# Layer 1 of a fused convolution kernel: POOL's work on VectorE, row normalisation on ScalarE, a new order on every engine, shared PSUM banks, and the next image's statistics

## The chip, the cores and the metric

One core of a Trainium2 chip runs the whole program: eight images of 64 channels and 256x256 pixels, in f32. The metric is the time of one execution on the device, in microseconds (us); 0.2% of it (62 us) is about what a measurement can tell from no change.

## The reference, cut to what matters

```python
x = x + L0(gn(x))            # layer 0: 1x1 conv, silu, three depthwise convs, 1x1 conv, gates
x = x + L1(gn(x))            # layer 1
def gn(v):                   # 32 groups: two channels each, over the whole image
    return (v - mean) / sqrt(var + 1e-5)
def L1(x):                   # E = 76 channels in each of q, k, v, v_value
    hidden = einsum('bchw,oc->bohw', x, w_hidden)          # 64 -> 4E
    hdw = depthwise_conv3x3(hidden, w_dw)
    q, k, v, v_value = split(hdw, 4)
    qf, kf, vf = rfft2(8x8 patches of q), of k, of v * fft_param   # tiny parts replaced by 1e-10
    qk = qf * kf;  out1 = irfft2(|vf| * exp(i (arg qf - arg kf)))
    out2 = irfft2(|qk| * exp(i arg vf)); out3 = irfft2(|qk| * exp(i (arg qf - arg kf)))
    cat = concat(v_value * layernorm(out_j), j = 1..3)     # over the E channels
    return einsum('bchw,oc->bohw', cat, w_proj)            # 3E -> 64
```

## The kernel before, in words

Five streams of instructions (PE, VectorE = DVE, ScalarE = ACT, POOL, and SyncE for the DMAs) run in the order in which they are written; semaphores tie them together. An outer loop goes over the eight images. For one image the stages follow each other: statistics of x, the mix (layer 0's convolutions, 64 units of two row pairs), the gates and a second group norm, the residual (x read again, the result x1 stored to HBM), then layer 1. At the image's end SyncE waits until its last output is stored, and raises `image_done`, on which every engine waits.

**Statistics.** `load_x` fetches x in 16 chunks of 1 MB (two DMAs each) into the big tile `img`; DVE takes `bn_stats` of four units per chunk (L1022), then `group_norm` gives mean and rstd, with which the mix begins (L1035).

**Layer 1** runs 128 steps per image, 1024 in all; a step is a block of eight rows by 64 columns, cut into four pixel groups q = 0..3 of 128 pixels. The helper `bodies` calls a function `layer1(m, s, g)` on each engine once per step, and each engine works on several steps at once:
- PE: the inverse transform of step m-3 (`idft`, GR and GI, L586, L587), the fused 1x1 and 3x3 convolution of step m (`conv`: per q, three products with WA, L604, one with WB over all 128 rows, L605, and one over rows 0 to 63, L606), transposes of `cat` of step m-4 (L627), the forward transform of step m (`dft`, six products with FR and FI, L614), the projection of step m-4 (`project`, L636).
- ACT: empties PSUM (`evacuate` into `hdw` L765, transposed `cat` L810, spectra into `spec` L819) and does relu thresholds, squares, logarithms, roots.
- DVE: the rows' normalisation for the convolution (`normalise_rows`, L1244, in three of four steps), the residual (L1234), the amplitudes (`spectra`, L1173 to L1186), `deviations` (L1198, L1200), `normalised` (L1223), `guard` (L1149), `crossed` (L1159 to L1165), `variances` (L1205, L1208).
- POOL: gate by v_value (L880, three products), norms (L887), sums of logarithms (L891, L893), v times its parameter (L897).

PSUM has eight banks: conv uses banks 0 and 1 in turn, the transposes, spectra and projection share 2 to 4, the inverse transforms have 5 to 7. An f32 matmul shows as two records (passes) in the profile. What sets the order is the order in which each engine's function is written, and the waits:

```python
for k in range(6):                                          # dft, on PE
    if 6 * t + k >= 3:
        pe.wait_ge(ft_done, b * USES + use(n, t, k) - 2)    # the bank's last user is emptied
```

## Time and profile before

| | |
|---|---|
| median of three runs | 31206.0 us (31203.82 to 31209.47) |
| the profiled execution | 31272.32 us, its span 31270.7 us |
| busy: PE, DVE, ACT, POOL | 89%, 82%, 54%, 39% of the span |
| mean granted TensorE clock | 0.952 of full speed |

The profile is of one execution. Times in its rows are us from the span's start, durations us or, as a mean of one instruction, ns. Line numbers (L604) are those of the kernel before. A busy share over the whole span is an average over stages with different limits, so the stages are read one by one.

### The profile page before, as it was taken

Reading aid. Unit: us, or ns where it says so; the run is one execution under the profiler, and the core shown is the slowest. Engines: PE = TensorE matmul, PEld = TensorE weight load, DVE = VectorE, ACT = ScalarE, POOL = GpSimd, SP = SyncE. Lnnn points to the kernel's source line nnn. Section 1 sums busy time; section 2 is a strip of 40 time slices with the busy share of each in tenths; the row PEclk is TensorE's granted clock in tenths of the full one; section 3 lists DMA queues with packets and bytes.
Section 4 is the critical chain, followed back from the end, with each engine's and each line's share of the span. In section 5 each row is a group of like instructions: output and inputs, shape, how many; then the busy total and the mean of one; then the engine's idle time right before and its main releaser. Section 6 shows DMA issues by size and latency. Waiting matters only on the chain.

```text
span 31270.7 us, 398411 instructions
## 1 busy us (share of the span) xinstructions
PE 27707.1 (89%) x108858; PEld 16166.8 (52%) x108858; DVE 25719.3 (82%) x38255; ACT 16897.8 (54%) x33368; POOL 12122.9 (39%) x8196
## 2 busy tenths in 40 slices
PE   7799987999879998799987999879998799987999
PEld 3455534555345554455544555445554455544555
DVE  7688876888778887788877888778887788877888
ACT  4455554555555555555554555545555555554555
POOL 1344413444134441344414444144441444414444
PEclk9899988999889998899988999989999899998999
DMA  1211112111121111211112111121111211112111
GB/s 25 67 37 37 34 23 67 36 37 34 25 69 37 35 32 24 69 37 37 31 24 69 37 37 31 24 69 37 37 31 23 70 36 37 33 22 70 37 37 31
DMA packets 1035091, 1236.21 MB, mean 40 GB/s; under 512 B 47658, under 2 KB 966806, under 8 KB 966934
## 3 DMA queue, kind: packets, MB, share of 16 engines
q1 hardware_dynamic: 1033623, 1222.66, 16.8%
q14 instruction: 1282, 10.50, 0.1%
q8 instruction: 186, 3.05, 0.0%
HBM read 951.54 MB, written 270.86 MB: 39 GB/s over the span
## 4 chain that ended last, share of the span: by engine, by line
issue 45%; PE 27%; POOL 18%; ACT 4%; DMA 3%; SPq 1%; DVE 1%; ACTq 1%; POOLq 1%; DVEq 0%
PE psum L604 9%; POOL arena L880 5%; POOL arena L887 5%; PE psum L606 4%; POOL arena L897 3%; PE psum L605 3%; PE psum L614 3%; PE psum L586 2%; DMA x_scratch<-arena 2%; POOL arena L893 2%; PE psum L636 2%; PE psum L587 2%; ACT arena L813 2%; POOL arena L891 2%; POOL arena L848 2%
## 5 line engine op out<-in xcount | busy, mean ns | idle before, releaser
L880 POOL TENSOR_TENSOR arena<-arena 128x304 f32<-128x304 f32 x3072 | 4271.3, 1415 | 9865.8 <-ACT arena L795 9865.8
L604 PE MATMUL psum<-WA,arena 128*128 128x304 f32 x24576 | 7294.8, 433 | 194.6 <-DVE arena L1244 194.6
L765 ACT ACTIVATE arena<-psum 128x304 f32<-128x304 f32 x4096 | 1737.6, 424 | 8637.7 <-PE psum L606 8637.7
L604 PEld LDWEIGHTS psum<-WA,arena 128*128 128x128 f32 x24576 | 4421.3, 190 | 2683.7 <-issue 1469.2
L1058 DVE SCALAR_TENSOR_TENSOR arena<-arena,tap_w 128x512 f32<-128x512 f32 x4096 | 3094.7, 756 | 145.4
L606 PE MATMUL psum<-WB,arena 64*128 64x304 f32 x8192 | 3180.3, 468 | 0.0
L605 PE MATMUL psum<-WB,arena 128*128 128x304 f32 x8192 | 2767.6, 419 | 0.0
L614 PE MATMUL psum<-arena,FI 128*80 128x304 f32 x6144 | 2138.3, 430 | 609.1 <-ACT arena L819 609.1
L848 POOL TENSOR_TENSOR arena<-arena 128x512 f32<-128x512 f32 x512 | 652.5, 1274 | 5122.7 <-ACT arena L703 5122.7
L819 ACT ACTIVATE arena<-psum 80x304 f32<-80x304 f32 x6144 | 2342.0, 415 | 407.9 <-PE psum L614 218.2
L1149 DVE SCALAR_TENSOR_TENSOR arena<-arena 80x1216 f32<-80x1216 f32 (+1 forms) x2048 | 2480.0, 1251 | 41.4 <-ACT arena L776 41.4
L887 POOL TENSOR_TENSOR arena<-arena 80x912 f32<-80x912 f32 x1024 | 2413.6, 2357 | 173.5 <-ACT arena L802 173.3
L1244 DVE TENSOR_SCALAR arena<-arena,cols 64x2048 f32<-64x2048 f32 (+1 forms) x768 | 1728.0, 2252 | 877.2 <-DMA arena<-x_scratch 868.9
L586 PE MATMUL psum<-arena,GR 80*128 80x304 f32 x6144 | 2209.0, 441 | 26.8 <-issue 26.8
L897 POOL TENSOR_TENSOR arena<-arena,param 80x608 f32<-80x608 f32 x1024 | 1831.6, 1789 | 931.1 <-ACT arena L819 930.6
L614 PE MATMUL psum<-arena,FR 128*80 128x304 f32 x6144 | 2115.5, 426 | 18.3 <-ACT arena L765 18.3
L587 PE MATMUL psum<-arena,GI 80*128 80x304 f32 x6144 | 2102.5, 424 | 0.0
L683 ACT ACTIVATE arena<-psum,cols 64x512 f32<-64x512 f32 (+1 forms) x3312 | 2078.3, 650 | 32.2
L606 PEld LDWEIGHTS psum<-WB,arena 64*128 64x128 f32 x8192 | 1206.7, 185 | 1688.5 <-issue 1688.5
L1159 DVE TENSOR_TENSOR arena<-arena 80x1216 f32<-80x1216 f32 x1024 | 2075.2, 2027 | 0.0
L479 PE MATMUL psum<-cols,consts 128*128 128x1 f32 x128 | 37.5, 362 | 2142.1 <-DVE cols L998 2084.8
L1234 DVE TENSOR_TENSOR arena<-arena,psum 128x256 f32<-128x256 f32 x1024 | 430.5, 420 | 1765.3 <-PE psum L636 1748.9
(162 smaller groups left out, 51735.8 us busy)
## 6 DMA issues: line engine op xcount, KB each, us to landing
arena<-x_scratch SPq DMA_DIRECT2D x1024, 512.0 KB, 8.2
arena<-in_x SPq DMA_DIRECT2D x512, 512.0 KB, 6.8
x_scratch<-arena SPq DMA_DIRECT2D x256, 512.0 KB, 6.9
arena<-x_scratch SPq DMA_DIRECT2D x512, 256.0 KB, 4.0
out<-arena SPq DMA_DIRECT2D x512, 256.0 KB, 3.3
arena<-band_scratch SPq DMA_DIRECT2D x8, 1344.0 KB, 6.3
band_scratch<-arena SPq DMA_DIRECT2D x1, 1344.0 KB, 4.8
x_scratch<-padrow SPq DMA_DIRECT2D x16, 64.0 KB, 2.0
```

The costliest lines, as they stand in the source:

```text
L586: mm(o, GR[:, :], z[:, 0, :], start=True, stop=False)
L587: mm(o, GI[:, :], z[:, 1, :], start=False, stop=True).then_inc(idft_done, 1)
L604: mm(o, pixels(2, 0, dx), WA[:, dx, :], start=(dx == 0), stop=False)
L605: mm(o, pixels(2, 1, 0), WB[:, 0, :], start=False, stop=False)
L606: mm(o, pixels(1, 1, 2), WB[0:64, 1, :], start=False, stop=True).then_inc(conv_done, 1)
L614: mm(psum[0:NF2, 2 + k % 3, 0:SBN], (FR, FI)[k % 2][:, :], hdw[:, t % 4, :, (k // 2) * E:(k // 2) * E + E], start=True, stop=True).then_in ...
L819: fn(spec[:, s % 2, c, :], psum[0:NF2, 2 + c % 3, 0:SBN], ACT.Copy).then_inc(ft_done, 1)
L880: last = tt(dev[:, (s - 3) % 2, j], dev[:, (s - 3) % 2, j], hdw[:, (s - 3) % 4, :, 3 * E:E4], ALU.mult)
L887: tt(n2[:, :, :], sv[:, :, 0, :], sv[:, :, 1, :], ALU.add).then_inc(n2_done, 1)
L897: tt(v, v, param[:, :].unsqueeze(1).to_broadcast([NF2, 2 * BLK, E]), ALU.mult).then_inc(vpar_done, 1)
L1058: i = v.scalar_tensor_tensor(o, rows, tap_w[:, k:k + 1], o, ALU.mult, ALU.add)
L1149: v.scalar_tensor_tensor(z, over[:, k0:k1, :].rearrange(flat), THR, z, ALU.subtract, ALU.min).then_inc(done, 1)
```

## The change

- **POOL does nothing in layer 1.** Its products and sums go to DVE (`v_times_param`, `norms`, `log_sums`, `gated`); v's two spectra are no longer copied by ACT, but multiplied out of PSUM by DVE into a tile of their own, `vspec`, four steps deep. `cross` is four deep too, `n2` and `root` two.
- **The rows' normalisation** goes from DVE to ACT, as an activation with scale rstd and bias -mean * rstd (`shift`).
- **New order** in ACT's and DVE's `layer1`.
- **PSUM**: the four pixel groups use banks 0, 1, 4, 0; dft uses 4, 3, 2 twice; the transposes 2, 3, 1; the projection 4. `conv` now works on pairs of q: full products of both, then the two half products together, one on rows 0 to 63, the other on rows 64 to 127 (WB's tap is stored in both halves).
- **Statistics of the next image**: during layer 1, SyncE fetches the next image's chunks one at a time into `xnext`, and DVE takes one `bn_stats` in every second step. For the first image a loop ahead of all does it, one chunk after the other. The load into `img` goes on during the mix, seven units ahead.

```diff
-        spec = carve(NF2, 2 * 6 * SBN).rearrange("p (k a n) -> p k a n", k=2, a=6)
+        spec = carve(NF2, 2 * 4 * SBN).rearrange("p (k a n) -> p k a n", k=2, a=4)
+        vspec = carve(NF2, 4 * 2 * SBN).rearrange("p (k a n) -> p k a n", k=4, a=2)
...
-        cross = carve(NF2, 2 * 2 * SBN).rearrange("p (k a n) -> p k a n", k=2, a=2)
-        n2 = carve(NF2, 3 * SBN).rearrange("p (a n) -> p a n", a=3)
+        cross = carve(NF2, 4 * 2 * SBN).rearrange("p (k a n) -> p k a n", k=4, a=2)
+        n2 = carve(NF2, 2 * 3 * SBN).rearrange("p (k a n) -> p k a n", k=2, a=3)
...
+        xnext = carve(128, 2048)
...
+        conv_bank = (0, 1, 4, 0)
+        dft_bank = (4, 3, 2, 4, 3, 2)
+        cat_bank = (2, 3, 1)
...
+            def load_next(image, j):
+                xn = x_in[image].rearrange("o c (i q) w -> (o q) c i w", q=2)
+                for q in range(2):
+                    sp.dma_start(pairs(xnext[64 * q:64 * q + 64, :]),
...
+            with sp.Fori(0, N_CHUNKS) as j:
+                sp.wait_ge(xnext_stats, j * 4)
+                load_next(slice(0, 1), j)
...
+                for k in range(2):
+                    load_x(k, k)
+                with sp.Fori(1, N_CHUNKS // 2) as i:
+                    for k in range(2):
+                        sp.wait_ge(y_done, b * UNITS + i * 8 + (4 * k - 7))
...
+                load_next(following, 0)
+                for j in (1, 2):
+                    sp.wait_ge(yp_done, b * PROWS + j)
+                    load_rows(j)
+                with sp.Fori(1, PROWS // 2 - 1) as i:
+                    sp.wait_ge(xnext_stats, b * UNITS + i * 4 + UNITS)
+                    load_next(following, i)
                     for k in range(2):
...
-                def conv(n, t, row):
+                def conv(n, t, row, pair):
...
+                        if q == 2 and 1 <= t:
+                            pe.wait_ge(ft_done, b * EMPTIED + out_(n - 1, t - 1, 3) + 1)
...
+                        if q == 3:
+                            pe.wait_ge(hdw_done, b * 4 * NSB + 4 * n + 1)
                         for dx in range(3):
-                            mm(o, pixels(2, 0, dx), WA[:, dx, :], start=(dx == 0), stop=False)
-                        mm(o, pixels(2, 1, 0), WB[:, 0, :], start=False, stop=False)
-                        mm(o, pixels(1, 1, 2), WB[0:64, 1, :], start=False, stop=True).then_inc(conv_done, 1)
+                            mm(o, pixels(q, slice(0, 128), 0, dx), WA[:, dx, :], start=(dx == 0), stop=False)
...
+                    for h in range(2):
+                        rows = slice(64 * h, 64 * h + 64)
+                        mm(psum[:, conv_bank[2 * pair + h], 0:E4], pixels(2 * pair + h, rows, 1, 2 - h), WB[rows, 1, :],
+                           start=False, stop=True).then_inc(conv_done, 1)
...
                     pe.wait_ge(hdw_done, b * 4 * NSB + 4 * n + 4)
                     for k in range(6):
-                        if 6 * t + k >= 3:
-                            pe.wait_ge(ft_done, b * USES + use(n, t, k) - 2)
-                        mm(psum[0:NF2, 2 + k % 3, 0:SBN], (FR, FI)[k % 2][:, :],
+                        if k == 0:
+                            pe.wait_ge(hdw_done, b * 4 * NSB + 4 * n + 3)
+                        if k in (1, 2) and t >= 4:
+                            pe.wait_ge(ft_done, b * EMPTIED + tout(n, t, 2 - k) + 1)
+                        if k in (1, 2) and 1 <= t < 4:
+                            pe.wait_ge(vft_done, b * 2 * NSB + 2 * n - 2 + k)
+                        if k >= 3:
...
+                def normalise_rows(row, k, part):
...
+                    p0, p1, a, w0 = ((0, 128, 0, 1), (0, 64, 1, 1), (64, 128, 1, 0))[part]
+                    i = fn(ynorm[p0:p1, k, a, w0:w0 + W, :].rearrange("p w r -> p r w"), xraw[p0:p1, a],
+                           ACT.Identity, bias=shift[p0:p1], scale=cols[p0:p1, 23:24])
...
+                def spectrum(n, t):
+                    if t >= 2:
+                        act.wait_ge(prod_done, b * NSB + n - 1)
+                    for c in range(4):
+                        act.wait_ge(dft_done, b * USES + use(n, t, c) + 1)
+                        fn(spec[:, t % 2, c, :], psum[0:NF2, dft_bank[c], 0:SBN], ACT.Copy).then_inc(ft_done, 1)
...
                 def layer1(m, s, g):
...
+                        thresholds(m - 1, s - 1)
+                    if 4 <= s < NSB + 4:
+                        rstds(m - 4, s - 4)
+                    if 2 <= s < NSB + 2:
+                        roots(m - 2, s - 2)
+                    if new:
+                        spectrum_squares(m - 1, s - 1)
+                    if old:
+                        copy_vv(m - 3, s - 3)
+                        deviation_squares(m - 3, s - 3)
+                    if s == 0:
+                        for part in range(3):
+                            normalise_rows(0, 0, part)
                     if s < NSB:
                         evacuate(m, s, 0)
...
+                    if new:
+                        logs(m - 1, s - 1)
+                    if s % SBROW >= 1 and s < NSB - SBROW:
+                        row = m // SBROW if isinstance(m, int) else g * 2 + (s % LBODY) // SBROW
+                        normalise_rows(row + 1, (s // SBROW + 1) % 2, s % SBROW - 1)
                     if s < NSB:
                         evacuate(m, s, 2)
...
+                        transposed(m, s)
                     if s < NSB:
...
-                        fn(root, lsum, ACT.Exp, scale=-0.5).then_inc(root_done, 1)
...
+                def v_times_param(n, t):
+                    if t >= 4:
+                        dve.wait_ge(outs_done, b * NSB + n - 3)
+                    for c in (4, 5):
+                        dve.wait_ge(dft_done, b * USES + use(n, t, c) + 1)
+                        v.tensor_tensor(vspec[:, t % 4, c - 4, :].rearrange("p (b e) -> p b e", e=E),
+                                        psum[0:NF2, dft_bank[c], 0:SBN].rearrange("p (b e) -> p b e", e=E),
...
+                def norms(n, t):
+                    dve.wait_ge(sq_done, b * NSB + n + 1)
+                    sv = squares.rearrange("p (a c) n -> p a c n", c=2)
+                    v.tensor_tensor(n2[:, t % 2], sv[:, :, 0, :], sv[:, :, 1, :], ALU.add).then_inc(n2_done, 1)
...
+                def log_sums(n, t):
+                    dve.wait_ge(ln_done, b * NSB + n + 1)
...
+                def gated(n, t):
+                    dve.wait_ge(dsq_done, b * 3 * NSB + 3 * n + 3)
+                    for j in range(3):
+                        last = v.tensor_tensor(dev[:, t % 2, j], dev[:, t % 2, j], hdw[:, t % 4, :, 3 * E:E4],
...
                     if 1 <= s < NSB + 1:
                         guard(m - 1, s - 1)
                         crossed(m - 1, s - 1)
+                    if s >= 5:
+                        residual1(m - 5, s - 5, (m - 5) // 8 + 1 if isinstance(m, int) else g + (s % LBODY >= 5))
                     if 3 <= s < NSB + 3:
+                        deviations(m - 3, s - 3)
+                    if 1 <= s < NSB + 1:
+                        norms(m - 1, s - 1)
+                    if 4 <= s < NSB + 4:
+                        normalised(m - 4, s - 4)
+                    if 2 <= s < NSB + 2:
+                        spectra(m - 2, s - 2)
+                    if 1 <= s < NSB + 1:
+                        log_sums(m - 1, s - 1)
+                    if 3 <= s < NSB + 3:
+                        gated(m - 3, s - 3)
                         variances(m - 3, s - 3)
+                    if s < NSB:
+                        v_times_param(m, s)
+                    if s < NSB and s % 2 == 0:
+                        chunk = m // 8 if isinstance(m, int) else g
+                        next_stats(chunk, s % 8 // 2, b * 512 + chunk * 32 + 544)
```

The instruction streams show the move. First PE, from the end of the inverse transform to the first transposes, one step of the loop; names in brackets are the semaphores waited for. Before:

```order
L606 MATMUL psum<-WB,arena 128x304
L596 REGISTER_ALU
L604 MATMUL psum<-WA,arena 128x304 [waits hdw_evacuated]
L604 MATMUL psum<-WA,arena 128x304 x2
L605 MATMUL psum<-WB,arena 128x304
L606 MATMUL psum<-WB,arena 128x304
L596 REGISTER_ALU
L604 MATMUL psum<-WA,arena 128x304 [waits hdw_evacuated]
L604 MATMUL psum<-WA,arena 128x304 x2
L605 MATMUL psum<-WB,arena 128x304
L606 MATMUL psum<-WB,arena 128x304
L624 REGISTER_ALU [waits residual_added,vv_in_cat,cat_done]
```

After, the same place (L655, L656, L660 and L691 are the new lines of L604, L605, L606 and L627):

```order
L655 MATMUL psum<-WA,arena 128x304 x2
L656 MATMUL psum<-WB,arena 128x304
L660 MATMUL psum<-WB,arena 128x304 x2
L649 REGISTER_ALU
L655 MATMUL psum<-WA,arena 128x304 [waits dft_evacuated]
L655 MATMUL psum<-WA,arena 128x304 x2
L656 MATMUL psum<-WB,arena 128x304
L653 REGISTER_ALU
L655 MATMUL psum<-WA,arena 128x304 [waits hdw_evacuated]
L655 MATMUL psum<-WA,arena 128x304 x2
L656 MATMUL psum<-WB,arena 128x304
L660 MATMUL psum<-WB,arena 128x304 x2
```

The half products, one after each q before, now stand two by two (L660 x2), and a third q waits for spectra and for the first q's evacuation.

Second ACT, from the last evacuation of a step to the first thresholds of the next. Before:

```order
L765 ACTIVATE arena<-psum 128x304 [waits conv_done]
L807 ISA
L810 ACTIVATE arena<-psum 128x512 [waits proj_done,dft_done]
L807 ISA
L810 ACTIVATE arena<-psum 128x512 [waits dft_done]
L807 ISA
L810 ACTIVATE arena<-psum 48x512 [waits dft_done]
L813 ACTIVATE arena<-arena 80x912 [waits norms2_done]
L816 REGISTER_ALU
L818 ISA [waits outs_done]
L819 ACTIVATE arena<-psum 80x304 [waits dft_done]
```

After (L845, L901, L908, L852 are the new lines of L765, L810, L819, L776):

```order
L845 ACTIVATE arena<-psum 128x304 [waits conv_done]
L898 REGISTER_ALU
L901 ACTIVATE arena<-psum 128x512 [waits proj_done,dft_done]
L898 REGISTER_ALU
L901 ACTIVATE arena<-psum 128x512 [waits dft_done]
L898 REGISTER_ALU
L901 ACTIVATE arena<-psum 48x512 [waits dft_done]
L907 REGISTER_ALU [waits cross_products]
L908 ACTIVATE arena<-psum 80x304 [waits dft_done]
L907 REGISTER_ALU
L908 ACTIVATE arena<-psum 80x304 [waits dft_done]
```

The logarithms (L813) no longer stand between the transposed copies and the spectra's copies, and behind four copies in place of six the thresholds come at once.

Third the end of a step on DVE, where POOL's work now stands. After:

```order
L1295 TENSOR_TENSOR arena<-arena 80x304 [waits reciprocal_root,norm_logs]
L1297 TENSOR_TENSOR arena<-arena 80x304 [waits norm_logs_two]
L1303 TENSOR_TENSOR arena<-arena 128x304 [waits ln_devsq]
L1303 TENSOR_TENSOR arena<-arena 128x304 x2
L1321 TENSOR_REDUCE arena<-arena 128x12 [waits ln_devsq]
L1323 ISA
L1324 TENSOR_SCALAR arena<-arena 128x12 [waits ln_var]
L1278 ISA
L1280 ISA [waits outs_done]
L1281 TENSOR_TENSOR arena<-psum,param 80x304 [waits dft_done]
```

L1297 is the second sum of logarithms, L1303 the gate, L1281 v times its parameter; before they stood on POOL as L893, L880 and L897.

## Rows read from the trace of the kernel before

**Rows 1.** The page, busy time of each engine (share of the span), instructions.

```profile
PE 27707.1 (89%) x108858; PEld 16166.8 (52%) x108858; DVE 25719.3 (82%) x38255; ACT 16897.8 (54%) x33368; POOL 12122.9 (39%) x8196
```

**Rows 2.** Windows, two stages: length, busy PE PEld DVE ACT POOL, clock, DMA.

```profile
1142.00:3992.00 2850.00, 2744.17 (x11262) 1635.61 (x11264) 2446.98 (x3421) 1577.38 (x3328) 1332.00 (x896) 0.99 0.15 35
...
3998.00:4102.00 104.00, 1.18 (x4) 1.01 (x4) 43.29 (x82) 1.90 (x3) 0.00 (x0) 0.50 0.81 161
```

**Rows 3.** Windows, the projection's matmuls (L636) alone in layer 1.

```profile
5500.00:7500.00 2000.00, 153.04 (x1104) 62.51 (x1104) 1.00 0.16 37
```

**Rows 4.** Timeline of PE, one step of layer 1: start, length, what, idle before.

```profile
2401.58 1.66 PE L636 MATMUL psum<-arena,WP 128*64 128x256 f32 x12
2403.18 0.78 PE L586 MATMUL psum<-arena,GR 80*128 80x304 f32 x2
...
2406.35 1.70 PE L604 MATMUL psum<-WA,arena 128*128 128x304 f32 x6
2407.89 0.68 PE L605 MATMUL psum<-WB,arena 128*128 128x304 f32 x2
...
2418.05 1.53 PE L627 MATMUL psum<-consts,arena 128*128 128x128 f32 x12
2419.41 0.71 PE L614 MATMUL psum<-arena,FR 128*80 128x304 f32 x2
...
2423.76 1.66 PE L636 MATMUL psum<-arena,WP 128*64 128x256 f32 x12
```

**Rows 5.** Timeline of PE, 0.03 us at the projection's start.

```profile
2401.58 0.44 PE L636 MATMUL psum<-arena,WP 128*64 128x256 f32 x2
```

**Rows 6.** Waits of PE in 2700 us of layer 1: us in total, times, longest.

```profile
PE psum L614 <- ACT arena L819: 71.8, 123, 1.5
```

**Rows 7.** Timeline of ACT, the end of the same step.

```profile
2418.15 0.42 ACT L765 ACTIVATE arena<-psum 128x304 f32<-128x304 f32 x1 [0.83 <-PE psum L606]
2418.74 1.55 ACT L810 ACTIVATE arena<-psum 128x512 f32<-128x512 f32 x3 [0.16 <-PE psum L627]
2420.75 0.96 ACT L813 ACTIVATE arena<-arena 80x912 f32<-80x912 f32 x1 [0.45 <-POOL arena L887]
2421.61 1.02 ACT L819 ACTIVATE arena<-psum 80x304 f32<-80x304 f32 x3
```

**Rows 8.** Timeline of DVE, the same step.

```profile
2404.77 0.46 DVE L1174 TENSOR_TENSOR arena<-arena 80x304 f32<-80x304 f32 x1
...
2414.65 2.05 DVE L1159 TENSOR_TENSOR arena<-arena 80x1216 f32<-80x1216 f32 x1
```

**Rows 9.** Timeline of DVE at layer 1's start, POOL idle there.

```profile
1163.51 1.41 DVE L1159 TENSOR_TENSOR arena<-arena 80x1216 f32<-80x1216 f32 x1
1164.95 0.47 DVE L1164 TENSOR_TENSOR arena<-arena 80x304 f32<-80x304 f32 x1
```

**Rows 10.** Groups by line and shape, DVE, layer 1: count, busy us, mean ns, idle before.

```profile
L1165 DVE TENSOR_TENSOR arena<-arena 80x304 f32<-80x304 f32 x123 | 211.7, 1721 | 0.0
L1200 DVE SCALAR_TENSOR_TENSOR arena<-arena,psum 128x304 f32<-128x304 f32 x371 | 174.8, 471 | 12.6
...
L1244 DVE TENSOR_SCALAR arena<-arena,cols 64x2048 f32<-64x2048 f32 x60 | 137.5, 2291 | 1.0
...
L1205 DVE TENSOR_REDUCE arena<-arena 128x12 f32<-128x912 f32 x123 | 133.7, 1087 | 1.0 <-ACT arena L795 1.0
```

**Rows 11.** Groups by line and shape, ACT, layer 1.

```profile
L776 ACT ACTIVATE arena<-arena,cols 80x1216 f32<-80x1216 f32 x123 | 159.3, 1295 | 36.0 <-issue 36.0
...
L779 ACT ACTIVATE arena<-arena,cols 80x608 f32<-80x608 f32 x123 | 97.4, 792 | 15.2 <-POOL arena L897 15.2
```

**Rows 12.** Timeline of DVE, statistics of the second image, first to last row.

```profile
3998.37 0.07 DVE L1012 MEMSET arena<- 128x16 f32 x1 [5.23 <-SPq L450]
...
4006.81 2.47 DVE L1022 BATCH_NORM_STATS2 stats<-arena  x4 [7.47 <-DMA arena<-in_x]
...
4101.80 1.46 DVE L1035 TENSOR_SCALAR arena<-arena,cols 128x512 f32<-128x512 f32 x3
```

More of the change, by code:

```diff
@@ L192, in build @@
         image_done = sem("image_done")
[L193 to L194 removed]
+        x_in_sems = [sem(f"x_loaded{k}") for k in range(2)]
+        xnext_loaded = sem("x_next_loaded")
+        xnext_stats = sem("x_next_stats")
         gn = sem("gn_small")
@@ L983, in _, with next_stats @@
             v.memset(padrow[:, :], 0.0).then_inc(setup_done, 1)
+            def next_stats(chunk, u, loaded_):
+                if u == 0:
+                    dve.wait_ge(xnext_loaded, loaded_)
+                v.bn_stats(stats[:, bass.ds(chunk * 4 + u, 1), :],
+                           xnext[:, 512 * u:512 * u + 512]).then_inc(xnext_stats, 1)
+            with dve.Fori(0, N_CHUNKS) as j:
+                for u in range(4):
+                    next_stats(j, u, j * 32 + 32)
             with dve.Fori(0, B) as b:
```

309 lines of the change are left out of this document (143 added, 166 removed).

## The prediction

> **What bounds the kernel now.** I read the page first: PE is busy for 89% of the span and DVE for 82%, POOL for 39% [rows 1]. Shares over a whole span hide where the time is, so I went by stages. Layer 1 takes 2850 of an image's some 3900 us, and in it PE is busy for 2744 us and DVE for 2447 us [rows 2]. The stage from an image's start to its first normalised unit takes 103 us, and PE does nothing there: DMA is busy at 0.81, PE has two matmuls for a group norm [rows 2]. These are the two stages that the change touches; the mix, the gates and the residual keep their instructions.
>
> In layer 1 the projection comes once a step with 12 records, so 1104 records in 2000 us are 92 steps of 21.74 us [rows 3]. One step of PE, read from start to start [rows 4]: projection 1.60 us (2401.58 to 2403.18), inverse transform 3.17 (to 2406.35), convolution 11.70 (to 2418.05), transposes 1.36 (to 2419.41), forward transform 4.35 (to 2423.76). Full passes follow each other at (2407.89 - 2406.35) / 6 = 0.257 us [rows 4], so the 12 passes of the forward transform would take 3.08 without a wait, and the step 20.91. The average step has 0.83 more. Of it 71.8 / 123 = 0.58 us is named: PE waits for ACT's copy of a spectrum [rows 6]. ACT shows why: the three transposed copies start at 2418.74 and take 1.55, then the logarithms wait for POOL's norms until 2420.75, and only behind them, at 2421.61, comes the first spectrum's copy, whose bank the fourth product needs [rows 7]. So PE is the bound, with one wait a step that ACT's order and POOL cause; DVE, at 2447 / 2850 = 86%, is close behind.
>
> **The change, part by part.**
>
> *Convolution on PE.* One pixel group takes 11.70 / 4 = 2.925 us; its ten passes are 2.57 of it, and 0.355 goes when the array changes to half its rows and back. A pair after: 16 full passes 4.11, two passes of half products 0.51 if the two halves run at the same time, one change 0.355, together 4.98; two pairs 9.96 against 11.70. The trace before has no two products on different halves of the rows, so I bound the price. The nearest row is the projection, whose products go to different halves of the columns: at its start two passes begin within 0.03 us [rows 5], and its 12 passes of 256 columns take 1.60, where one after the other they would take 12 x 0.257 x 256 / 304 = 2.60. The other end is no overlap at all: 0.51 more a pair, 1.03 a step. I take the first, since the projection is the only pair of half-array products there is, and keep the second for the range.
>
> The Trainium skill, on its page "TensorE: Matmul & The Clock Gate" (section "The mechanism"), says that matmuls start and end in strict program order. By that rule, with both passes of one half ahead of both of the other, a pair would take three slots in place of two, 0.26 more, 0.51 a step. The projection's row speaks against it, since its second record starts with the first. It is a rival below.
>
> *PE's wait in the forward transform.* The logarithms leave the place between the transposed and the spectra's copies, and no longer wait for POOL. With ACT's rows, counted from the transposes' start T: transposed copies end at 2.24 (2418.74 + 1.55 - 2418.05), or at 2.6 now that two evacuations of 0.42 stand together ahead of them [rows 7]; the first spectrum is copied at 3.0. PE by its own pace wants that bank at 1.36 + 3 x 0.51 = 2.9. That leaves a wait of about 0.1; with as much for the second transposed copy, which the second product now needs, I take 0.2 (bounds 0 and today's 0.83). The sum for PE is 1.60 + 3.17 + 9.96 + 1.36 + 3.28 = 19.37 us a step.
>
> *The new bank sharing* adds two waits on PE. The fourth group uses the first group's bank: it starts 2.06 us (eight passes) after pair 0's end, and the first evacuation needs 0.42 plus a start, if ACT is free. The third group uses the projection's bank and waits for the residual on DVE. From the forward transform's end that is the thresholds 1.30 [rows 11], two guards of 1.41 and 0.78, products 2.38 and the residual 0.42, some 6.3 us; PE comes there after 1.60 + 3.17 + 4.98 = 9.75. Both are covered; queued behind either are the second pair, the transposes and the transform.
>
> *DVE.* From L1174 to L1159 its instructions stand without a gap: 9.88 us for most of the amplitudes, deviations, normalised and both guards [rows 8]. With the residual 0.42 and L1173 0.47 that is 10.77. The products of crossed: L1159 takes 2.05 beside POOL [rows 8], but 1.41 where POOL is idle, and L1164 0.47 there [rows 9]; L1165, of the same shape, takes 1.72 on average [rows 10]. POOL falls silent in layer 1, so I take the idle rows: 1.44 + 0.94 = 2.38. Variances 1.09 [rows 10] and a small one, 0.2: 1.29. What stays is 14.44. New: norms, 912 wide, between 0.47 at 304 and 1.41 at 1216, 1.10; two sums of logarithms 0.94; three gates 1.41; v times parameter, from PSUM as L1200 does at 0.47 [rows 10], 0.94; half a bn_stats, 2.47 / 8 = 0.31 [rows 12]. That is 4.70, in all 19.14 us a step. The normalisation, 2.29 us in three steps of four [rows 10], is gone. So DVE ends up level with PE, with 0.23 to spare; it also waits some 0.3 for the thresholds in the steps without bn_stats. That is why I do not go below 19.3.
>
> *ACT.* The normalisation there is 2048 wide, an operation that no row shows. From L779 (608 wide, 0.792) and L776 (1216 wide, 1.295) it is 0.83 ns an element [rows 11], so 1.98 us; the upper end is DVE's 2.29 for the same strides [rows 10]. It stands with the logarithms (0.96) between the evacuations of the two pairs. There ACT has 4.98 - 2 x 0.42 = 4.1 us, so about 1.1 is left. Two spectra less save 0.8. ACT was busy for 1577 of 2850 us [rows 2], so nothing of this shows unless the cover goes; then every further us falls on the forward transform, in three steps of four.
>
> *Statistics.* From the image's start at 3998.37 to the mix at 4101.80 there are 103.4 us, and the first chunk landed after 8.4 (4006.81) [rows 12]. After the change the group norm runs at once and the mix starts when the first chunk is there: 95 us saved for each of seven images, 665. The first image pays: 16 chunks one after the other, each 8.4 + 2.5, are 175 us where the whole stage took 103, so about 79 more with the group norm. Net 586. The fetches for the next image add 16 chunks to a layer 1 with a DMA share of 0.15 [rows 2], each asked for two steps (39 us) ahead; SyncE's rows are asked for before it stops for a store, no longer behind it. I cost both at nothing; without the cover a chunk is 8.4 us, 16 times an image.
>
> **The sum.** (21.74 - 19.37) x 1024 = 2427 and 586 make 3013. The profiled execution took 31272, which is 66 above the median of the runs, so 31272 - 3013 - 66 = 28193, and I say **28190 us**.
>
> **The rivals.**
> - *Half products one after the other*: PE 20.40 a step, 1055 more: 29245. For it: no row shows row halves. Against: the projection. Chance 0.12.
> - *Three slots*, by the strict order: 0.51 a step, 526 more: 28720. Chance 0.08.
> - *DVE becomes the bound.* With 19.14 of work, and waits for ACT (thresholds, squares, logarithms, deviation squares) in an order where each engine waits for the other, one us of waits makes 20.4 a step: 29250. For it: DVE has nine waits on ACT and PE in a step, and POOL no longer takes work off its path. Against: from the transform's end to the norms the chain is 6.3 + 2.7 (deviations) + 1.1 = 10.1 us, level with PE's pair 0 at 9.75, and the rest of the step has 3 us of slack at the transposes. Chance 0.18.
> - *Slower than before: ACT's strided normalisation.* If it costs far more than 1.98, the evacuations of pair 1 come late, and PE stands at the forward transform. To lose the 586 of the statistics as well, the step must pass 21.74 + 0.57 = 22.31, 2.94 more than forecast; over three steps in four that is 3.9 us, and with the slack of 1.1 the instruction must take 7.0. At 8 us the step is 23.05: 1342 more than before, less 586, 31960. Against: DVE does the same strides in 2.29. Chance 0.03.
> - A gain of less than half, from waits that I don't see (29300 to 31100): 0.07.
>
> **How the numbers follow.** The forecast has 0.52. Its low end is a step of 19.1 (no waits, the tail of an image without POOL): some 340 less, 27850. The high end takes in the first three rivals: 29300. Faster by over 0.2% 0.95, within 0.2% (62 us, about what a measurement tells from no change) 0.01, slower 0.04.
>
> **What would show it.** Projections 19.4 us apart; the two half products starting together, pairs of about 5 us; no wait of PE for a spectrum over 0.2; L1159's line at 1.41 and the 304-wide ones at 0.47 on DVE; normalisations near 2.0 on ACT; 8 us from an image's start to the mix, and 175 before the first. A step set by DVE shows PE idle ahead of the inverse transform or the transposes; half products one after the other show 0.26 between their starts.

## The result, and the profile after

The changed kernel takes **29258.0 us** (median of four, 29242.3 to 29262.6), beside 31207.7 us for the kernel before: a ratio of 0.9373, 95% interval 0.9357 to 0.9389. The profiled execution took 29261.3 us, its span 29259.5. That is inside the range (27850 to 29300), 42 us under its upper end, but 1068 us above the forecast of 28190: of 3013 us that the sum promised, 1950 came.

The page after, the line of each engine, where [rows 1] stood before:

```profile
PE 26196.5 (90%) x108858; PEld 15955.5 (55%) x108858; DVE 24248.4 (83%) x45752; ACT 19335.2 (66%) x32088; POOL 1431.9 (5%) x1028
```

PE's busy share hardly moves, and tells nothing again. By stages, the windows of layer 1 and of the end of an image's statistics (same columns as [rows 2]):

```profile
1218.00:3880.00 2662.00, 2549.61 (x11264) 1607.08 (x11264) 2305.10 (x4416) 1870.96 (x3166) 0.00 (x0) 0.98 0.19 43
3880.00:3889.00 9.00, 0.59 (x2) 0.50 (x2) 2.74 (x13) 1.28 (x1) 0.00 (x0) 0.50 0.28 64
```

Layer 1 of the first image went from 2850 to 2662 us (the mean of the eight from 2845 to 2662), 1.47 us a step, where 2.37 were forecast; and the gap from layer 1's last projection to the group norm's first product on PE from 107 us (3992.7 to 4099.3) to 9 (3879.5 to 3888.25). So the loss against the forecast is in layer 1. One step of it on PE, in which ACT normalises, and the start of a step in which it doesn't (beside [rows 4]):

```profile
1406.15 0.78 PE L627 MATMUL psum<-arena,GR 80*128 80x304 f32 x2
1409.33 1.70 PE L655 MATMUL psum<-WA,arena 128*128 128x304 f32 x6
...
1413.51 0.78 PE L660 MATMUL psum<-WB,arena 64*128 64x304 f32 x4
1414.22 1.80 PE L655 MATMUL psum<-WA,arena 128*128 128x304 f32 x6
...
1419.23 1.53 PE L691 MATMUL psum<-consts,arena 128*128 128x128 f32 x12
1420.82 0.73 PE L676 MATMUL psum<-arena,FR 128*80 128x304 f32 x2
...
1424.42 1.66 PE L702 MATMUL psum<-arena,WP 128*64 128x256 f32 x12
1426.02 0.78 PE L627 MATMUL psum<-arena,GR 80*128 80x304 f32 x2
...
1465.51 0.78 PE L627 MATMUL psum<-arena,GR 80*128 80x304 f32 x2
```

From start to start: inverse transform 3.18, convolution 9.90 (11.70 before), transposes 1.59, forward transform 3.60, projection 1.60, in all 19.87. The fourth step of each four, the one without a normalisation, is the last before 1465.51 and takes 19.30, with transposes of 1.37 and a transform of 3.26; the other three take 19.84, 19.87 and 20.19. So the convolution came as forecast (9.96), and the step as such too (19.37). What is above it has two parts.

**ACT's normalisation is too long.** The same step on ACT, whose end of a step stood in [rows 7] before:

```profile
1414.47 0.74 ACT L845 ACTIVATE arena<-psum 128x304 f32<-128x304 f32 x2 [1.19 <-PE psum L660]
1415.09 0.96 ACT L888 ACTIVATE arena<-arena 80x912 f32<-80x912 f32 x1
1415.94 4.20 ACT L835 ACTIVATE arena<-arena,cols 64x2048 f32<-64x2048 f32 x1
1419.91 0.79 ACT L845 ACTIVATE arena<-psum 128x304 f32<-128x304 f32 x2
1420.58 1.56 ACT L901 ACTIVATE arena<-psum 128x512 f32<-128x512 f32 x3
```

It takes 4.20 us where the sum had 1.98 and its upper bound 2.29. The second pair's products end near 1419.2, but ACT empties them only at 1419.91, and the transform behind waits.

**Once in eight steps both ACT and DVE stand still.** Layer 1 is a loop whose code holds eight steps, and at its end each engine jumps back. Around such a jump, PE:

```profile
1532.76 0.78 PE L660 MATMUL psum<-WB,arena 64*128 64x304 f32 x4
1537.67 3.41 PE L655 MATMUL psum<-WA,arena 128*128 128x304 f32 x6 [4.13 <-DVE arena L1350]
1540.87 1.22 PE L656 MATMUL psum<-WB,arena 128*128 128x304 f32 x2
...
1545.56 0.66 PE L691 MATMUL psum<-consts,arena 128*128 128x128 f32 x4
```

The second pair takes from 1533.5 to 1545.56, 12.1 us where 5.0 is usual; over the 104 steps behind a jump (13 in each image) the convolution takes 16.16 us on average, 6.3 more than elsewhere. PE names the residual (L1350) as what it waited for. But that is only the last link. ACT and DVE before it:

```profile
1521.87 1.44 ACT L908 ACTIVATE arena<-psum 80x304 f32<-80x304 f32 x3
1531.59 1.31 ACT L852 ACTIVATE arena<-arena,cols 80x1216 f32<-80x1216 f32 x1 [8.29 <-issue]
```

```profile
1523.40 0.98 DVE L1281 TENSOR_TENSOR arena<-psum,param 80x304 f32<-80x304 f32 x2 [1.43 <-PE psum L676]
1532.94 2.12 DVE L1234 SCALAR_TENSOR_TENSOR arena<-arena 80x1216 f32<-80x1216 f32 x2 [8.55 <-ACT arena L852]
...
1537.21 0.41 DVE L1350 TENSOR_TENSOR arena<-arena,psum 128x256 f32<-128x256 f32 x1
```

ACT is idle for 8.29 us and the row says "issue": nothing that the profile shows released it. DVE's row names ACT, so this row alone doesn't tell whether DVE was held up by itself too (run 8 does). The same wait before the change was at most 3.4 us, as the groups of waits in 2300 us of layer 1 show (us in total, times, longest), before

```profile
ACT arena L776 <- issue: 33.7, 13, 3.4
```

and after:

```profile
DVE arena L1234 <- ACT arena L852: 120.9, 48, 8.7
ACT arena L852 <- issue: 103.9, 13, 8.3
...
PE psum L655 <- DVE arena L1350: 53.1, 13, 4.3
```

The thirteen waits of ACT are the thirteen jumps. What differs is SyncE and the DMA engines. SyncE asks for the next rows (four DMAs of 512 KB) here:

```profile
1519.54 2.68 SPq L443 DMA_DIRECT2D arena<-x_scratch  x4
```

and the first row has the DMA share (the last column but one) in the time that ACT stands, the second PE's clock (the column before it) after PE's own idle time:

```profile
1523.00:1531.30 8.30, 8.30 (x39) 5.38 (x38) 0.94 (x2) 0.31 (x1) 0.00 (x0) 1.00 0.88 195
...
1537.60:1542.20 4.60, 4.53 (x9) 3.17 (x10) 4.24 (x11) 2.79 (x6) 0.00 (x0) 0.50 0.48 116
```

Before the change the same jump of ACT, at 1475.4, met quiet DMA engines:

```profile
1475.40:1478.10 2.70, 2.70 (x15) 1.79 (x14) 2.03 (x5) 0.39 (x2) 1.00 (x1) 1.00 0.03 9
```

The trace also has what ACT waits for. The DMA queues in the stretch in which it stands, 1523.0 to 1531.3, are (packets, MB, share of the 16 engines):

```profile
q1 hardware_dynamic: 253, 1.58, 85.3%
q14 instruction: 3, 0.02, 1.4%
q8 instruction: 1, 0.02, 1.0%
```

The two queues named "instruction" fetch code, going by their name. Until 1527.0, 4 us behind the jump, neither has a packet, and q1, which carries the loads and stores, has 142; the first instruction packet starts at 1527.08. Over the 104 jumps the first starts 4.7 us behind ACT's jump (median).

After its 4.13 us of idle time PE also runs at a granted clock of 0.50, the 1.2 GHz level, until 1543.5: six passes take 3.41 us, not 1.70. Of the 6.3 us of a jump some 4.1 are idle time and most of the rest is the lower clock.

**The theories.** A: the step is right, and two things were added to it, ACT's strided access (three steps in four) and a code fetch of ACT and DVE at the jump that queues behind the rows' load, which the change had moved ahead of it. B, for the first: the operation is slow on ACT at any stride; for the second: the shared PSUM bank, which makes the third pixel group wait for the residual, or the larger loop body.

### The profile page after: what moved, and what is told of

The parts are those of the page before. It is cut to its first block, busy times and chain, and to the rows that moved or that the text cites. A ratio compares the mean times of both kernels' runs of the same rounds, so it can differ in the third digit from the quotient of the medians.

```text
span 29259.5 us, 398246 instructions
## 1 busy us (share of the span) xinstructions
PE 26196.5 (90%) x108858; PEld 15955.5 (55%) x108858; DVE 24248.4 (83%) x45752; ACT 19335.2 (66%) x32088; POOL 1431.9 (5%) x1028
## 4 chain that ended last, share of the span: by engine, by line
issue 84%; PE 8%; DMA 2%; POOL 2%; ACT 2%; SPq 1%; DVE 0%; ACTq 0%; POOLq 0%; DVEq 0%
DMA x_scratch<-arena 2%; PE psum L655 2%; POOL arena L954 2%; PE psum L676 1%; PE psum L605 1%; PE psum L627 1%; ACT arena L835 1%; PE psum L656 1%; PE psum L702 1%; PE psum L628 1%; SPq L402 0%; PE psum L660 0%; ACT arena L802 0%; SPq L409 0%; ACT arena L901 0%
## 5 line engine op out<-in xcount | busy, mean ns | idle before, releaser
L655 PE MATMUL psum<-WA,arena 128*128 128x304 f32 x24576 | 7257.3, 432 | 667.5 <-DVE arena L1350 426.7
L655 PEld LDWEIGHTS psum<-WA,arena 128*128 128x128 f32 x24576 | 4683.6, 194 | 2664.3 <-issue 716.0
L884 ACT ACTIVATE arena<-arena 128x304 f32<-128x304 f32 x3072 | 1403.1, 457 | 2917.6 <-DVE arena L1316 2917.6
L835 ACT ACTIVATE arena<-arena,cols 64x2048 f32<-64x2048 f32 (+1 forms) x768 | 3196.1, 4164 | 136.4 <-DMA arena<-x_scratch 129.8
L656 PE MATMUL psum<-WB,arena 128*128 128x304 f32 x8192 | 2810.4, 425 | 0.0
L845 ACT ACTIVATE arena<-psum 128x304 f32<-128x304 f32 x4096 | 1524.3, 423 | 1765.6 <-PE psum L660 1759.0
L627 PE MATMUL psum<-arena,GR 80*128 80x304 f32 x6144 | 2200.2, 440 | 0.0
L1281 DVE TENSOR_TENSOR arena<-psum,param 80x304 f32<-80x304 f32 x2048 | 946.4, 470 | 1435.1 <-PE psum L676 1375.6
L908 ACT ACTIVATE arena<-psum 80x304 f32<-80x304 f32 x4096 | 1714.2, 418 | 303.9 <-PE psum L676 59.7
L852 ACT ACTIVATE arena<-arena,cols 80x1216 f32<-80x1216 f32 x1024 | 1341.1, 1310 | 864.8 <-issue 833.5
L656 PEld LDWEIGHTS psum<-WB,arena 128*128 128x128 f32 x8192 | 1585.7, 194 | 560.9 <-issue 34.8
L702 PE MATMUL psum<-arena,WP 128*64 128x256 f32 (+1 forms) x12288 | 1737.4, 401 | 22.4 <-ACT arena L901 22.4
L548 PE MATMUL psum<-arena,K 128*128 128x512 f32 x3840 | 1710.8, 591 | 0.0
L691 PE MATMUL psum<-consts,arena 128*128 128x128 f32 (+1 forms) x12288 | 1607.3, 282 | 108.8 <-DVE arena L1339 108.8
L901 ACT ACTIVATE arena<-psum 128x512 f32<-128x512 f32 (+1 forms) x3072 | 1587.4, 592 | 111.6 <-PE psum L691 111.6
```

Of the source, the lines that this page charges most:

```text
L548: mm(o, K5[:, 1, dx, :], near[:, above:above + 2, dx:dx + W], start=False, stop=False)
L627: mm(o, GR[:, :], z[:, 0, :], start=True, stop=False)
L655: mm(o, pixels(q, slice(0, 128), 0, dx), WA[:, dx, :], start=(dx == 0), stop=False)
L656: mm(o, pixels(q, slice(0, 128), 1, 0), WB[:, 0, :], start=False, stop=False)
L702: last = mm(psum[64 * h:64 * h + 64, proj_bank, 0:256], WP[0:rows, k, :], catT[0:rows, k, 256 * h:256 * h + 256], start=(k == 0), stop=(k ...
L835: i = fn(ynorm[p0:p1, k, a, w0:w0 + W, :].rearrange("p w r -> p r w"), xraw[p0:p1, a], ACT.Identity, bias=shift[p0:p1], scale=cols[p0:p1, ...
```

## The experiments

Each was run beside the kernel before; times are medians of four runs.

**1. Rows behind the store.** SyncE's order of the kernel before, in the changed kernel (the diff ahead of the prediction doesn't show this part of the change):

```diff
-                    if more:
-                        sp.wait_ge(yp_done, b * PROWS + i * 2 + (k + 1))
-                        load_rows(i * 2 + (k + 1))
                     store_rows(i * 2 + (k - 2), k)
                     sp.wait_ge(st_sems[k], b * 512 + i * 32)
                     load_residual(i * 2 + k, k)
+                    if more:
+                        sp.wait_ge(yp_done, b * PROWS + i * 2 + (k + 1))
+                        load_rows(i * 2 + (k + 1))
```

> The changed kernel, with one thing moved: in SyncE's loop the load of the next rows stands again behind the store and the residual's load of the same turn, as in the kernel before, instead of ahead of them. Theory A (the jump back at the end of the eight-step loop makes ACT and DVE fetch code, and the fetch waits behind 2 MB of rows that are now asked for 3.5 us ahead of the jump): the idle time behind ACT's and DVE's jump falls from 8.0 and 8.6 us to the 2.6 and 2.8 of the kernel before, the convolution at the jump falls from 16.1 to 9.9 us, and 13 jumps x 8 images x about 7 us give 730: 28530 us. Theory B (the stall belongs to the changed loop body or to the third pixel group's new wait for the residual, not to the load): the idle time stays at 8, and the time within 60 us of 29258.

**28655.6 us**, ratio 0.9178 (0.9163 to 0.9193): 602 us less. ACT at the jump, and SyncE's rows, now 15 us behind it:

```profile
1514.50 1.94 ACT L908 ACTIVATE arena<-psum 80x304 f32<-80x304 f32 x4
1519.26 1.31 ACT L852 ACTIVATE arena<-arena,cols 80x1216 f32<-80x1216 f32 x1 [2.82 <-issue]
```

```profile
1531.92 2.68 SPq L443 DMA_DIRECT2D arena<-x_scratch  x4
```

The convolution is 9.91 us on average and 10.27 at most. The first instruction packet now starts 0.2 us behind ACT's jump (median), where it was 4.7. Theory A holds, with the loop body and the shared bank unchanged. That 602 came and not 730 is mostly the second step behind the jump, which still takes 20.8 us and not 19.8 (104 x 1.0): ACT starts 2.8 us late there and normalises.

**2. Normalisation in the order of the output.**

```diff
-                    i = fn(ynorm[p0:p1, k, a, w0:w0 + W, :].rearrange("p w r -> p r w"), xraw[p0:p1, a],
+                    i = fn(ynorm[p0:p1, k, a, w0:w0 + W, :], xraw[p0:p1, a].rearrange("p r w -> p w r"),
```

> The changed kernel, with ACT's normalisation going through its elements in the order of the output: the reads are now 256 elements apart and the writes next to each other, where the reads were next to each other and the writes 8 apart. Theory A (ACT pays for writes that are 8 elements apart: 4.16 us for 2048 elements where 0.83 ns an element gave 1.98): the instruction takes about 2.0 us, the transposes and the transform lose their waits (0.54, 0.54 and 0.9 us in three steps of four), and the time falls by 0.49 x 1024 = 500 to 28760 us. Theory B (any stride on one side is as dear, or reads with a big stride are dearer): 4.2 us or more, and the time stays at 29258 or rises.

**29174.5 us**, 84 less. The group of the 64-row parts (busy us, mean ns):

```profile
L835 ACT ACTIVATE arena<-arena,cols 64x2048 f32<-64x2048 f32 x56 | 225.6, 4028 | 0.7
```

Reads 1 KB apart are as dear as writes 32 bytes apart. Theory B, as it was put here, holds; whether it is stride or operation, this run can't tell.

**3. Half products in turn.**

```diff
-                        rows = slice(64 * h, 64 * h + 64)
-                        mm(psum[:, conv_bank[2 * pair + h], 0:E4], pixels(2 * pair + h, rows, 1, 2 - h), WB[rows, 1, :],
+                        rows = slice(0, 64)
+                        mm(psum[:, conv_bank[2 * pair + h], 0:E4], pixels(2 * pair + h, rows, 1, 2), WB[rows, 1, :],
```

> The changed kernel, with both half products of a pair on rows 0 to 63, as before the change, and still next to each other. Theory A (the pairs on different halves of the rows run at the same time): 0.51 us more a pair, the convolution goes from 9.91 to 10.9 us a step, and the time rises by 1.03 x 1024 = 1055 to about 30310 us; somewhat less if ACT's normalisation is covered by the longer step. Theory B (the gain of the convolution comes from fewer changes of the array's size, and the halves run one after the other anyhow): no change, 29258 us.

**29638.3 us**, 380 more, between the two. The four half passes of a pair, 0.78 us in the changed kernel, take

```profile
1450.41 1.29 PE L660 MATMUL psum<-WB,arena 64*128 64x304 f32 x4
```

0.51 more, and the convolution 10.92 us: PE lost the 1.03 us a step of theory A. But transposes and transform are then 1.37 and 3.25 in all steps, as ACT's 4.2 us fit between longer pairs: each step is 20.3. So the halves do run at the same time, and 0.6 us of what they give went to ACT's normalisation.

**4. Normalisation back on DVE**, with the instruction of the kernel before:

```diff
...
+                    i = v.tensor_scalar(ynorm[p0:p1, k, a, w0:w0 + W, :].rearrange("p w r -> p r w"),
+                                        xraw[p0:p1, a], mean[p0:p1], rstd[p0:p1], ALU.subtract, ALU.mult)
...
+                    if s % SBROW >= 1 and s < NSB - SBROW:
+                        row = m // SBROW if isinstance(m, int) else g * 2 + (s % LBODY) // SBROW
+                        normalise_rows(row + 1, (s // SBROW + 1) % 2, s % SBROW - 1)
                     if s < NSB:
                         v_times_param(m, s)
```

> The changed kernel, with the rows' normalisation back on DVE, ahead of v times its parameter, where DVE waits 1.3 to 1.4 us for PE. Theory A (DVE has no room: 18.6 us of work and waits a step, 0.34 of bn_stats and 1.72 of normalisation make 20.6, above PE's 19.3): DVE sets the pace, and the step goes from 19.80 to about 20.6: 30100 us. Theory B (the cost on ACT, 4.16 us, is worse than the 2.29 on DVE, which goes partly into DVE's wait): the step goes to about 19.5 and the time to 28900 us.

**28786.4 us**, 472 less, nearer to theory B's number, but not for its reason. The instruction takes 2.14 us on DVE. Away from the jump the mean step is 19.90, as long as with ACT (19.89), and longest now is the convolution, 10.51: DVE comes late to v times its parameter (L1263), ACT waits for that,

```profile
ACT arena L843 <- DVE arena L1263: 326.1, 114, 3.8
```

and empties the convolution's banks late. So DVE has no room for the normalisation either, as theory A says, though a step of 20.6 didn't come. What went is most of the stall: the convolution behind a jump takes 12.68 us, not 16.16. The rows are normalised later, so SyncE asks for the next ones after ACT's jump:

```profile
1508.37 1.31 ACT L840 ACTIVATE arena<-arena,cols 80x1216 f32<-80x1216 f32 x1 [2.49 <-issue]
```

```profile
1510.65 2.69 SPq L443 DMA_DIRECT2D arena<-x_scratch  x4
```

A second way of moving the load away, without touching SyncE's order, gives the same short fetch.

**5. Normalisation with nothing strided**, on the kernel of run 1:

```diff
-                    i = fn(ynorm[p0:p1, k, a, w0:w0 + W, :].rearrange("p w r -> p r w"), xraw[p0:p1, a],
+                    i = fn(ynorm[p0:p1, k, a, w0:w0 + W, :].rearrange("p w r -> p (w r)"),
+                           xraw[p0:p1, a].rearrange("p r w -> p (r w)"),
```

> The kernel of the run with the rows behind the store (28656 us, plain step 19.88), with ACT's normalisation reading and writing its 2048 elements one behind the other; the normalised pixels then lie in the order of the rows and not of the columns, so this part of the result is not the reference's. Theory A (the stride costs, on whichever side it lies): the instruction takes about 2.0 us in place of 4.17, the step falls to the 19.30 of the steps without it, and the time to about 28060 us. Theory B (the operation itself, an Identity with a scale and a bias read from columns, is slow at this width): 4 us still, and 28650 us.

**27986.0 us**, ratio 0.8962 (0.8947 to 0.8977), and

```profile
L835 ACT ACTIVATE arena<-arena,cols 64x2048 f32<-64x2048 f32 x60 | 125.1, 2085 | 0.8
```

The same operation and width without strides: 2.09 us, and a mean step of 19.30. Theory A: the stride doubles it, on either side.

**6. Normalisation shared**, on the kernel of run 1: rows 0 to 5 on ACT, 6 and 7 on DVE, which has a semaphore of its own for it.

```diff
-                    i = fn(ynorm[p0:p1, k, a, w0:w0 + W, :].rearrange("p w r -> p r w"), xraw[p0:p1, a],
+                    i = fn(ynorm[p0:p1, k, a, w0:w0 + W, 0:6].rearrange("p w r -> p r w"), xraw[p0:p1, a, 0:6],
...
+                    i = v.tensor_scalar(ynorm[p0:p1, k, a, w0:w0 + W, 6:8].rearrange("p w r -> p r w"),
+                                        xraw[p0:p1, a, 6:8], mean[p0:p1], rstd[p0:p1], ALU.subtract, ALU.mult)
...
```

> The kernel with the rows behind the store (28656 us), with each part of the normalisation shared: ACT takes six of the eight rows (1536 elements), DVE two (512), ahead of v times its parameter. Theory A (ACT has about 3.1 us between the evacuations of the two pairs, so 3.1 us of normalisation shows nowhere, and DVE's 0.55 to 0.6 falls into its wait of 1.3 for PE): every step 19.3 to 19.4, 28100 to 28200 us, with a result like the reference's. Theory B (the engines are tied so closely that what ACT saves DVE loses): 28500 to 28700 us.

**28060.7 us**, ratio 0.8986 (0.8971 to 0.9001), 595 less than run 1. ACT's part takes

```profile
L839 ACT ACTIVATE arena<-arena,cols 64x1536 f32<-64x1536 f32 x60 | 191.9, 3199 | 0.8
```

about what the prediction's slack allows (1.98 + 1.1), and the mean step is 19.35. Run 5, which has no stride at all, gains a little more, 670 us.

**7. No statistics of the next image**, on the kernel of run 1: `next_stats` and `load_next` left out of layer 1.

```diff
...
-                    if s < NSB and s % 2 == 0:
-                        chunk = m // 8 if isinstance(m, int) else g
-                        next_stats(chunk, s % 8 // 2, b * 512 + chunk * 32 + 544)
```

> The kernel with the rows behind the store (28656 us), without the fetches and the bn_stats of the next image in layer 1; all images then use the first one's statistics, so the result of the others is not the reference's. Theory A (both are covered, as the prediction costed them): 28620 to 28660 us. Theory B (0.34 us of bn_stats a step on DVE, and the fetches, cost their full time): 350 us less, 28300 us.

**28622.4 us**, 33 less, no more than the 62 us that a measurement can tell from no change. Fetches and `bn_stats` are covered, and DVE isn't the bound of this kernel: 0.34 us less work a step on it gives 0.03 at most.

**8. Residual first**, on the changed kernel: the call of `residual1` on DVE ahead of the guard.

```diff
+                    if s >= 5:
+                        residual1(m - 5, s - 5, (m - 5) // 8 + 1 if isinstance(m, int) else g + (s % LBODY >= 5))
                     if 1 <= s < NSB + 1:
                         guard(m - 1, s - 1)
                         crossed(m - 1, s - 1)
-                    if s >= 5:
-                        residual1(m - 5, s - 5, (m - 5) // 8 + 1 if isinstance(m, int) else g + (s % LBODY >= 5))
```

> The changed kernel (29258 us), with the residual ahead of the guard on DVE, so that the third pixel group's bank no longer waits behind the thresholds. Theory A (at the jump both ACT and DVE stand for 8 us, and PE needs the first pair's evacuation by ACT next, some 3 us later than the residual): the stall at the jump shrinks by less than 1 us of 6.2, within 100 us of 29258. Theory B (the stall comes from the shared bank's wait for the residual): the 4.1 us of idle time at the third group go, 104 times, 430 us, 28830 us.

**29374.9 us**, 117 more; the convolution behind a jump takes 17.66 us. PE's third group no longer waits for the residual, but its fourth for ACT's evacuation of the first, as its row on PE shows:

```profile
1533.64 3.28 PE L655 MATMUL psum<-WA,arena 128*128 128x304 f32 x6 [5.41 <-ACT arena L845]
```

So the bank that the trace named was the last link and not the cause. DVE's first instruction behind the jump is now the residual, which needs nothing of ACT, and it stands as long (us in total, times, longest):

```profile
DVE arena L1350 <- issue: 109.4, 13, 8.7
```

So DVE is held up by itself too.

**9. Shared normalisation and a faster first image**: run 6, with the first image's statistics taken from `img`, four chunks in flight.

```diff
-            with sp.Fori(0, N_CHUNKS) as j:
-                sp.wait_ge(xnext_stats, j * 4)
-                load_next(slice(0, 1), j)
...
+            with sp.Fori(0, N_CHUNKS // 4) as i:
+                for k in range(4):
+                    sp.wait_ge(first_loaded[k], i * 32)
+                    for q in range(2):
+                        sp.dma_start(img[64 * q:64 * q + 64, bass.ds(i * 32 + 8 * k, 8), :],
+                                     xf[q, :, bass.ds(i * 32 + 8 * k, 8), :]).then_inc(first_loaded[k], 16)
+            sp.wait_ge(xnext_stats, UNITS)
...
```

> The kernel with the rows behind the store and the shared normalisation (28061 us), and with the first image's statistics taken from 16 chunks fetched into the image's own place, four at a time, in place of one after the other through one buffer. Theory A (the first image's fetches were serial, 8.4 us and 2.5 of bn_stats each): the 69 us that the time up to the first layer 1 grew by come back, less some 8 for fetching the first chunk a second time: 28000 us. Theory B (the fetches are bound by the bandwidth either way): 28061 us.

**28008.4 us**, ratio 0.8971 (0.8956 to 0.8986), the lowest time with the reference's result: 52 less than run 6 by the medians, though the two intervals overlap. The traces show the gain more surely: the first group norm starts at 180.60, in the changed kernel at 263.72, and PE begins the first layer 1 at 1134.1, in run 6 at 1211.4.

**10. The gate back on POOL**, on the kernel of run 6: a POOL loop with the kernel before's three products, and no `gated` on DVE.

```diff
...
+                        pool.wait_ge(dsq_done, b * 3 * NSB + 3 * m - 6)
+                        for j in range(3):
+                            last = tt(dev[:, (s - 3) % 2, j], dev[:, (s - 3) % 2, j], hdw[:, (s - 3) % 4, :, 3 * E:E4], ALU.mult)
+                        last.then_inc(vv_done, 1)
...
-                        gated(m - 3, s - 3)
                         variances(m - 3, s - 3)
```

> The kernel with the rows behind the store and the shared normalisation (28061 us), with one of POOL's four pieces of work given back: the three gate products of a step run on POOL and not on DVE. Theory A (the two engines get in each other's way: in the kernel before, six groups of DVE's took 3.7 us a step more than after, beside 10.6 us of POOL's work, so 4.3 us of gate products cost DVE some 1.5 and save it 1.24): DVE's all-SBUF products show longer means than 1.41 and 0.47 again, and the time rises by 0 to 300 us. Theory B (POOL's help is free, and DVE is the looser for it): the means stay, and the time is 28061 or up to 50 less, as PE is the bound.

**28483.5 us**, 423 more. DVE's groups beside POOL's products:

```profile
L1353 DVE TENSOR_TENSOR arena<-arena 128x304 f32<-128x304 f32 x351 | 208.7, 646 | 9.2 <-DVE arena L1346 6.2
...
L1330 DVE SCALAR_TENSOR_TENSOR arena<-arena,psum 128x304 f32<-128x304 f32 x349 | 164.5, 471 | 11.9
...
L1343 DVE SCALAR_TENSOR_TENSOR arena<-arena 128x12 f32<-128x12 f32 x117 | 93.1, 796 | 0.0
```

The same products and the same 12-wide operation in run 6:

```profile
L1343 DVE TENSOR_TENSOR arena<-arena 128x304 f32<-128x304 f32 x357 | 148.2, 470 | 14.1 <-DVE arena L1336 11.5
...
L1333 DVE SCALAR_TENSOR_TENSOR arena<-arena 128x12 f32<-128x12 f32 x119 | 19.0, 160 | 0.0
```

What has both inputs in SBUF and meets POOL takes longer (470 to 646, 160 to 796 ns); what reads PSUM stays at 471. With the second 12-wide operation (172 to 756 ns) DVE's instructions get 1.75 us a step longer, and the three gate products gave back 1.40; the 0.35 between them is about what the mean step grew by (19.35 to 19.73). Theory A, and dearer than it said.

## Why the prediction was right and where it failed

The direction and the parts on PE were right by their mechanism. That the time lies inside the range is luck: the upper end, 29300, stood for three rivals, and none of them came; what came instead are two costs that the sum had too low.

- **Convolution** (9.96): right, 9.90, and the half products of a pair do run together (run 3: 1.03 us a step more without). *Half products one after the other* and *three slots* are out: four half passes start in two pairs, at 1413.51 and 1413.87, and the convolution is 9.90, where three slots would make it 10.47.
- **PE's wait in the forward transform** (3.28): right where nothing else interferes, 3.26. **The new banks' waits** are covered, but for the jump.
- **DVE** (19.14): the step's rows came as read with POOL idle ([rows 9]: 1.41 and 0.47), and run 10 shows what POOL's products would have cost. In all DVE is busy for 18.0 us a step (2305.10 / 128). *DVE becomes the bound* is out: with 0.34 us a step less on DVE the time stays (run 7). The 29250 that this rival gave is the measured time within 8 us: a number met by accident. But the rival was near: with 1.6 us a step more on DVE (run 4) it sets the pace. The row of [rows 9] after:

```profile
L1244 DVE TENSOR_TENSOR arena<-arena 80x1216 f32<-80x1216 f32 x128 | 181.0, 1414 | 0.0
```

- **ACT's normalisation** (1.98, bounds to 2.29) is the first step that failed. The mechanism stood in the text, with the slack of 1.1 us and what lies behind it; the size was wrong. 0.83 ns an element came from rows without strides ([rows 11]), the upper bound from DVE, and ACT needs 4.17 with the stride, twice the 2.09 without. Its price is 670 us by run 5, of which run 6 gets 595 back with the reference's result. It was on the way to the rival *ACT's strided normalisation*, and stayed short of the 7.0 us at which that one decides.
- **SyncE's rows "asked for before it stops for a store, no longer behind it"**, costed at nothing, is the second step that failed: 602 us (run 1). I looked for a row that comes late, and not for what the DMA engines carry at that moment: ACT's and DVE's code, at the jump of their loops. This cause was not among the rivals.
- **Statistics** (net 586): right, a little too high. The gap ahead of the group norm shrank by 98 us an image (95 forecast), but from the end of one layer 1 to the start of the next it is 89 (1052 to 963, means of seven): of the 9 between them some 6 are lost at the start of layer 1, where ACT now normalises the first rows and PE's pause is 30.0 us, not 24.4 (means of eight). The first image pays 76 (79 forecast): its layer 1 starts at 1218.3 and not at 1142.5. That is 548 net, less the 33 of run 7 if they are real.

The two failures together, 602 and 595 to 670 us, are a little more than the 1068 by which the forecast missed: run 6, which has neither stall nor late evacuations, takes 28061, 0.5% under the 28190.

On the fetch, the Trainium skill, on its page "Runtime: NRT & Kernel Launch" (section "Instruction fetch mechanics"), says that a taken branch to code outside of a small window has to fetch it by DMA before the engine goes on. The traces agree for ACT and DVE: instruction packets run while they stand, and from ACT's jump to its next instruction it is 2.6 us in the kernel before and in run 1, 8.1 with the load of rows in flight (medians). PE's jumps take at most 0.33.

## What to carry to other kernels

A load is not free because its data comes early: look at what else uses the DMA engines in its 10 us, and where the loops of other engines jump back. An "issue" of some us that comes once per loop body is worth testing as a code fetch, by moving the loads near it. The DMA queues named "instruction" show whether it is one. Price an operation that moves to another engine by a row of that engine with the same strides; where there is none, take twice the contiguous row as the upper bound, which would have held here, where another engine's row did not.

## What the runs showed of the hardware

- **Strides on ACT.** 2048 f32 elements: 2.09 us contiguous, 4.17 with writes 32 bytes apart, 4.03 with reads 1 KB apart; DVE does the first of these strides in 2.14 to 2.29; no run has its contiguous row at this width. At 512 elements it takes 0.55 us contiguous (the mix, L1123 of run 6) and 0.75 with these writes (L1364 of run 6). The Trainium skill, "SBUF — State Buffer" (section "Door 1: The DMA port swizzle"), says that SBUF has lines of 16 bytes and that an access that goes to a new line pays. The rows of both engines agree; ACT pays more, a factor of 2.0 against 1.4.
- **Code fetch.** From the jump to the next instruction ACT takes 2.56 us in run 1 and 8.05 in the changed kernel, DVE 2.89 and 8.67 (medians over the jumps); the DMA share in between is 0.05 and 0.88. The first instruction packet starts 0.2 and 4.7 us behind ACT's jump.
- **Halves of the rows.** Two half products on different halves of TensorE's rows start together:

```profile
1413.51 0.53 PE L660 MATMUL psum<-WB,arena 64*128 64x304 f32 x2
```

both within 0.03 us, as the projection's column halves did [rows 5].
